# A graph attention layer: the selection matrix built on ScalarE, and exponentials read from PSUM

**Profile.** One profiled execution on the slowest core, in us unless ns is written; L12 is line 12 of the kernel. 1 busy time (PEld: TensorE's weight loads), 2 busy tenths in 40 slices (PEclk: granted clock), 3 DMA queues, 4 the chain that ended last, 5 costly groups with the idle time before them and its releaser, 6 DMA issues.

```text
span 5176.7 us, 88866 instructions
## 1 busy us (share of the span) xinstructions
PE 2983.2 (58%) x17001; PEld 2661.1 (51%) x17002; DVE 3795.6 (73%) x8860; ACT 1637.7 (32%) x4136; POOL 3381.6 (65%) x3288
## 2 busy tenths in 40 slices
PE   0212546666666666666666666666666666666640
PEld 0212335555556655556555555555556565555540
DVE  9999986666666666666666666666666666666668
ACT  7785432222222222222222222222222222222225
POOL 0000027777777777777777777777777777777755
PEclk9556877777777777777777777777777777777755
DMA  0000223333333333333333333333333333333363
GB/s 34 0 0 22 85 68 100 100 99 99 100 99 99 99 100 98 99 99 100 99 100 99 99 99 99 100 99 101 100 101 99 99 99 98 99 100 99 99 68 85
DMA packets 208263, 458.72 MB, mean 89 GB/s; under 512 B 53994, under 2 KB 104678, under 8 KB 208102
## 3 DMA queue, kind: packets, MB, share of 16 engines
q0 software_dynamic: 154752, 422.78, 29.3%
q1 hardware_dynamic: 53478, 35.58, 2.3%
HBM read 438.90 MB, written 19.25 MB: 89 GB/s over the span
## 4 chain that ended last, share of the span: by engine, by line
POOL 24%; issue 24%; DVE 23%; DMA 23%; PE 3%; DVEq 2%; ACT 1%; POOLq 1%; SPq 0%; ACTq 0%
POOL kv L387 24%; DMA kv<-kv_rows,ring 22%; DVE keys L720 5%; DVE keys L721 4%; DVE acc L877 4%; DVE wgt L869 2%; PE psum L642 1%; DVE att L862 1%; DVE att L857 1%; PE psum L652 1%; DVE keys L966 1%; DVE keys L736 1%; DVE keys L737 1%; DVE keys L953 1%; PE psum L586 1%
## 5 line engine op out<-in xcount | busy, mean ns | idle before, releaser
L387 POOL DMA_INDIRECT kv<-kv_rows,ring x3224 | 3270.6, 1014 | 1250.3 <-issue 923.1
L642 PE MATMUL psum<-q_nodes,onehotT 128*128 x6448 | 1276.4, 359 | 1494.9 <-ACT onehotT L507 1490.6
L642 PEld LDWEIGHTS psum<-q_nodes,onehotT 128*128 128x128 f32 x6448 | 1079.1, 253 | 1685.1 <-issue 1685.1
L853 DVE TENSOR_TENSOR prod<-kv,psum 128x512 f32<-128x512 f32 x806 | 553.9, 687 | 1188.1 <-DMA kv<-kv_rows,ring 1131.7
L652 PE MATMUL psum<-wgt,onehot 128*128 128x136 f32 x6448 | 1328.8, 369 | 8.1 <-DVE wgt L869 8.1
L652 PEld LDWEIGHTS psum<-wgt,onehot 128*128 128x128 f32 x6448 | 1197.3, 269 | 9.0 <-DVE wgt L869 9.0
L501 ACT ACTIVATE wgt<-att 128x32 f32<-128x32 f32 x806 | 184.7, 229 | 3169.2 <-DVE att L862 2510.8
L877 DVE TENSOR_TENSOR acc<-acc,psum 128x136 f32 x3224 | 939.8, 291 | 124.7 <-PE psum L652 0.7
L869 DVE TENSOR_TENSOR wgt<-kv,wgt 128x512 f32<-128x512 f32 x806 | 557.5, 692 | 38.4 <-issue 35.1
L844 DVE TENSOR_TENSOR onehot<-iota,ring 128x512 bf16<-128x512 bf16 x806 | 550.8, 684 | 0.0
L857 DVE TENSOR_REDUCE att<-prod 128x32 f32<-128x512 f32 x806 | 546.9, 679 | 0.1
(11 more groups left out here) (101 smaller groups left out, 1015.7 us busy)
## 6 DMA issues: line engine op xcount, KB each, us to landing
kv<-kv_rows,ring POOLq DMA_INDIRECT x3224
kv_rows<-wgt SPq DMA_DIRECT2D x98, 128.0 KB, 1.7
kv<-in_x SPq DMA_DIRECT2D x26, 448.0 KB, 4.2
out<-keys SPq DMA_DIRECT2D x13, 448.0 KB, 3.3
acc<-in_src SPq DMA_DIRECT2D x1, 1562.5 KB, 6.9
acc<-in_dst SPq DMA_DIRECT2D x1, 781.5 KB, 9.9
acc<-in_dst SPq DMA_DIRECT2D x1, 781.0 KB, 8.4
kv<-in_x SPq DMA_DIRECT2D x2, 384.0 KB, 3.7
```

Source lines behind the costliest of these rows:

```text
L387: pool.indirect_dma_start(kv[:, j, t, :], None, kv_dram, bass.IndirectOffsetOnAxis(ap=ring[:, j, R_IDX, t:t + 1], axis=0)).then_inc(gather ...
L642: ins = pe.matmul(bank(2 + j % 2)[:, t * D:(t + 1) * D], onehotT[:, j % 2, t * P:(t + 1) * P], q_nodes[:, bass.ds(at[t], D)], start=True, ...
L853: dve.tensor_tensor(p, kv[:, j % 4, :, 0:D], ps, ALU.mult).then_inc(chain_v, 1)
```

**Old kernel.**

| | before |
|---|---|
| time, median of 3 runs | 5180.76 us (5175.96 to 5182.07) |
| span of the profiled execution | 5176.7 us |
| VectorE busy | 3795.6 us (73%) |
| GpSimd busy | 3381.6 us (65%) |
| TensorE matmul busy | 2983.2 us (58%); 64.94 us in the stretch 2500 to 2600 us, with 19 quads |
| ScalarE busy | 1637.7 us (32%) |
| ScalarE, mean of one: L494, L507, L501 | 622, 578, 229 ns |
| VectorE, mean of one: L844, L869, L853, L877 | 684, 692, 687, 291 ns |

**Task.**

```python
q = (rowEmbeds @ qTrans).reshape(e, h, hd)      # rows = src
k = (colEmbeds @ kTrans).reshape(e, h, hd)      # cols = dst
v = (colEmbeds @ vTrans).reshape(e, h, hd)
att = jnp.clip(jnp.einsum('ehd,ehd->eh', q, k), -10.0, 10.0)
expAtt = jnp.exp(att)
attNorm = jax.ops.segment_sum(expAtt, rows, num_segments=n)[rows]
att = expAtt / (attNorm + 1e-08)
res = jax.ops.segment_sum((att[:, :, None] * v).reshape(e, d), rows, num_segments=n)
# then: add the embeds, layer norm with scale and bias, add x, layer norm
```

**Modification.** The selection matrix is no longer compared on VectorE. ScalarE computes |column - node| from four passes with the node as a bias, in bf16, and then relu(1 - distance) over the quad, written in fp32. That one fp32 matrix serves the sum directly, and its transpose is now an fp32 transpose into a whole PSUM bank (one bank, where two were used in turn). The exponential is taken twice: once into PSUM, from where the weighting reads it, and once into SBUF as columns for the sum. The weighting and the accumulation of a quad now come one step earlier in the order of VectorE. The gather's indices and the node numbers are separate tiles.

```diff
             def copy_ring(q, j, gathers):
                 if gathers is not None:
                     act.wait_ge(gathered[j], gathers)
-                    act.wait_ge(oh_ready, q - 3)
-                act.activation(ring[:, j, :, :], quad_columns(q), ACT.Copy).then_inc(ring_ready, 1)
-
-            def expand(q, j, first2):
-
-                act.wait_ge(oh_ready, q + 1)
-                if not first2:
-                    act.wait_ge(seg_ready, q - 1)
-                act.activation(onehot32[:, j % 2, :], onehot[:, j % 4, :], ACT.Copy).then_inc(oh32_ready, 1)
+                act.activation(ring_loc[:, j, :], quad_columns(tiles_i, q), ACT.Copy, scale=-1.0)
+                act.activation(ring_idx[:, j, :], quad_columns(idx_i, q), ACT.Copy).then_inc(ring_ready, 1)
+
+            def onehots(q, j, first):
+
+                act.wait_ge(ring_ready, q + 1)
+                if not isinstance(q, int) or q:
+                    act.wait_ge(oh_ready, q)
+                for t in range(G):
+                    ins = act.activation(distance[:, t * P:(t + 1) * P], iota16[:, :], ACT.Abs, scale=1.0,
+                                         bias=ring_loc[:, j % 4, t:t + 1])
+                ins.then_inc(near_ready, 1)
+                if not first:
+                    act.wait_ge(seg_ready, q - 3)
+                act.wait_ge(near_ready, q + 1)
+                act.activation(onehot[:, j % 4, :], distance[:, :], ACT.Relu, scale=-1.0, bias=1.0).then_inc(oh_ready, 1)
 
             def exps(q, j, first2):
                 act.wait_ge(att_done, q + 1)
+                act.activation(W_BANK, att[:, j % 2, :], ACT.Exp).then_inc(exp_ready, 1)
                 if not first2:
                     act.wait_ge(seg_ready, q - 1)
                 a = att[:, j % 2, :].rearrange("p (g h) -> p g h", g=G)
-                act.activation(wgt[:, j % 2, :, D:WD], a, ACT.Exp).then_inc(exp_ready, 1)
+                act.activation(wgt[:, j % 2, :, D:WD], a, ACT.Exp).then_inc(cols_ready, 1)
 
             def move_T(q, j, first2):
                 act.wait_ge(t_ready, q + 1)
                 if not first2:
                     act.wait_ge(q_ready, q - 1)
-                act.activation(onehotT[:, j % 2, :], bank(j % 2)[:, 0:CH // 2].bitcast(bf16), ACT.Copy).then_inc(ohT_ready, 1)
+                act.activation(onehotT[:, j % 2, :], T_BANK, ACT.Copy).then_inc(ohT_ready, 1)
 
             for q in range(4):
                 copy_ring(q, q, None)
             act.wait_ge(decoded, 2)
-            for q in range(3):
-                move_T(q, q, q < 2)
+            onehots(0, 0, True)
+            onehots(1, 1, True)
+            move_T(0, 0, True)
+            onehots(2, 2, True)
+            move_T(1, 1, True)
             exps(0, 0, True)
 
             def steps(i, first):
                 for j in range(4):
                     s = i * 4 + j
+                    if has(s + 2):
+                        move_T(s + 2, j + 2, False)
+                    if has(s + 1):
+                        exps(s + 1, j + 1, first and j == 0)
                     if has(s + 4):
                         copy_ring(s + 4, j, i * (16 * G) + 16 * G)
-                    if has(s):
-                        expand(s, j, first and j < 2)
-                    if has(s + 1):
-                        exps(s + 1, j + 1, first and j == 0)
                     if has(s + 3):
-                        move_T(s + 3, j + 3, False)
+                        onehots(s + 3, j + 3, first and j == 0)
 
...
-            def transposes(q, j, first2):
+            def transposes(q, j, first):
                 pe.wait_ge(oh_ready, q + 1)
-                if not first2:
-                    pe.wait_ge(ohT_ready, q - 1)
+                if not first:
+                    pe.wait_ge(ohT_ready, q)
                 for t in range(G):
-                    ins = pe.transpose(bank(j % 2)[:, t * P // 2:(t + 1) * P // 2].bitcast(bf16),
-                                       onehot[:, j % 4, t * P:(t + 1) * P], ident16[:, :])
+                    ins = pe.transpose(T_BANK[:, t * P:(t + 1) * P], onehot[:, j % 4, t * P:(t + 1) * P], ident[:, :])
                 ins.then_inc(t_ready, 1)
 
...
             def segment_sum(q, j, first2):
+                pe.wait_ge(cols_ready, q + 1)
                 pe.wait_ge(w_done, q + 1)
-                pe.wait_ge(oh32_ready, q + 1)
                 if not first2:
                     pe.wait_ge(acc_done, (q - 1) * G)
                 for t in range(G):
-                    ins = pe.matmul(seg(j, t), onehot32[:, j % 2, t * P:(t + 1) * P], wgt[:, j % 2, t, :], start=True, stop=True)
+                    ins = pe.matmul(seg(j, t), onehot[:, j % 4, t * P:(t + 1) * P], wgt[:, j % 2, t, :], start=True, stop=True)
                 ins.then_inc(seg_ready, 1)
 
...
                 for j in range(4):
                     s = i * 4 + j
+                    if has(s):
+                        segment_sum(s, j, first and j < 2)
                     if has(s + 2):
                         gather_q(s + 2, j + 2, later[j], False)
                     if has(s + 3):
                         transposes(s + 3, j + 3, False)
-                    if has(s - 1) and not (first and j == 0):
-                        segment_sum(s - 1, j + 3, first and j <= 2)
 
...
-            def onehots(q, j, first):
-                dve.wait_ge(ring_ready, q + 1)
-                if not first:
-                    dve.wait_ge(t_ready, q - 3)
-                    dve.wait_ge(oh32_ready, q - 3)
-                oh = onehot[:, j % 4, :].rearrange("p (g n) -> p g n", g=G)
-                dve.tensor_tensor(oh, iota16[:, :].unsqueeze(1).to_broadcast([P, G, P]),
-                                  ring[:, j % 4, R_LOC, :].unsqueeze(2).to_broadcast([P, G, P]), ALU.is_equal
-                                  ).then_inc(oh_ready, 1)
-
...
-                e = wgt[:, j % 2, :, D:WD].unsqueeze(3).to_broadcast([P, G, H, HD])
+                e = W_BANK.rearrange("p (g h) -> p g h", g=G).unsqueeze(3).to_broadcast([P, G, H, HD])
                 dve.tensor_tensor(w, v, e, ALU.mult).then_inc(w_done, 1)
 
...
                     s = i * 4 + j
-                    old = has(s - 2) and not (first and j < 2)
+                    old = has(s - 1) and not (first and j == 0)
                     new = has(s + 1)
-                    if has(s - 1) and not (first and j == 0):
-                        weight(s - 1, j + 3)
-                    if has(s + 3):
-                        onehots(s + 3, j + 3, first and j == 0)
+                    if has(s):
+                        weight(s, j)
                     if j == 0:
-                        start = 0 if first else i * 4 - 2
-                        packed = packed_blocks(ET.DVE, start, 2 if first else sum(has(start + n) for n in range(4)))
+                        start = 0 if first else i * 4 - 1
+                        packed = packed_blocks(ET.DVE, start, 3 if first else sum(has(start + n) for n in range(4)))
                     if old:
-                        at = places(packed[j - 2 if first else j], WD)
+                        at = places(packed[j - 1 if first else j], WD)
+
+                    def add(t):
+                        if old:
+                            accumulate(s - 1, j + 3, t, at, first and j == 1)
+
+                    add(0)
+                    add(1)
                     if new:
                         products(s + 1, j + 1, (i + (j + 1) // 4) * (16 * G) + 16 * G)
-
-                    def add(t):
-                        if old:
-                            accumulate(s - 2, j + 2, t, at, first and j == 2)
-
-                    add(0)
-                    if new:
                         reduce_heads(s + 1, j + 1)
-                    add(1)
-                    if new:
                         clip(s + 1, j + 1)
                     add(2)
                     add(3)
 
```

More of the change, by code:

```diff
@@ L81, in build @@
         wgt = sb("wgt", [P, 2, G, WD], f32)
-        onehot = sb("onehot", [P, 4, G * P], bf16)
-        onehot32 = sb("onehot32", [P, 2, G * P], f32)
+        onehot = sb("onehot", [P, 4, G * P], f32)
+        distance = sb("distance", [P, G * P], bf16)
         onehotT = sb("onehotT", [P, 2, G * P], f32)
         att = sb("att", [P, 2, G * H], f32)
-        ring = sb("ring", [P, 4, 2, G], i32)
+        ring_idx = sb("ring_idx", [P, 4, G], i32)
+        ring_loc = sb("ring_loc", [P, 4, G], f32)
         ident = sb("ident", [P, P], f32)
-        ident16 = sb("ident16", [P, P], bf16)
         iota16 = sb("iota16", [P, P], bf16)
@@ L106, in build @@
         kv_out_buf = wgt[:, :, :, :].rearrange("p a b c -> p (a b c)")[:, 0:2 * KV].rearrange("p (s c) -> p s c", s=2)
-        cnt = onehot32[:, 1, 0:NB + 1]
-        thr = onehot32[:, 1, P:P + NB + 1]
+        cnt = onehot[:, 1, 0:NB + 1]
+        thr = onehot[:, 1, P:P + NB + 1]
         cnt_i = prod[:, P:2 * P].bitcast(i32)
@@ L112, in build @@
             keys[:, SIDE - QUADS:SIDE].bitcast(i32),
```

(30 more changed lines are left out.)

**Effect.** New time over old: 0.9576, so faster.

The changed kernel takes 4960.56 us (median, 4958.89 to 4963.12) against 5181.41 us before, a ratio of 0.9576 (95% interval 0.9563 to 0.959): 221 us less. The prediction was 4,968 us, between 4,945 and 5,050.

A forecast was written before the change was run, and what follows sets the result against it. The prediction took GpSimd's gather issues to bound the kernel: 5,181 us less 219 us from shorter issues gives 4,962, plus a few microseconds for fp32 transposes and hand-offs, so 4,968 us, between 4,945 and 5,050.

The forecast's parts named there:

- GpSimd's issues set the pace: Edge loop of 806 quads: 3,224 back-to-back gather issues, 1.31 us each with its gap, 5.26 us a quad.
- All issues fall to the median of before: Gather issues on GpSimd: mean falls from 1,014 to 946 ns, 219 us less over 3,224 issues.
- The change takes both causes away: Issues lengthened by VectorE: comparison leaves VectorE, weighting reads one input from PSUM, so no long issues remain.
- What is added fits beside it: Edge loop: added work stays off the path if within 5.0 us a quad; ScalarE about 3 us.
- The few microseconds that I gave back: Allowance added to the 4,962 us sum for fp32 transposes and new hand-offs, giving 4,968 us.
- TensorE rises from 3.4 to 3.8 us a quad: Edge loop: four fp32 transposes at 371 ns against 277 ns lift TensorE's work to about 3.8 us a quad.
- The way to the other side: Exponential-to-copy loop without slack between quads: 5.4 us at the lower clock, 113 us longer, ending at 5,294 us; slower 0.06.

**Why the prediction was right.**

The main cause of the 221 us: in the kernel before, GpSimd issues 3,224 gathers back to back and sets the pace, and an issue that begins while VectorE is in a tensor_tensor (an elementwise operation on two tensors) with both inputs in SBUF, more than about 0.04 us after it, is held: its usual 0.947 us run only from about 0.13 us before that instruction's end. The kernel had two such instructions for each quad of four gathers, the comparison and the weighting. After the change none is left, and the issues take 3053.3 us in place of 3270.6 us, 217 of the 220 us by which the span fell. With a tensor_tensor of 512 columns added to the changed kernel, the time was 4957.4 us when one input was in PSUM and 5035.8 us when both were in SBUF.

- **GpSimd's issues set the pace.** Predicted at 1.31 us an issue with its gap. Right: in every kernel of this study the time followed the busy time of the issues within 9 us (against the changed kernel, with the comparison alone back on VectorE: 92 us more of issues, 84 us more of time; with the weighting reading SBUF as well: 180.5 and 176; with the weighting alone reading SBUF, and an instruction of 0.68 us ahead of it: 83.5 and 79). Between 1,000 and 4,600 us no gap between issues of before or of after was over 0.306 us.
- **All issues fall to the median of before.** The sum (1,014 - 946) ns x 3,224 = 219 us was right: the mean became 947 ns.
- **The change takes both causes away.** It does, but their prices do not add. With the comparison back on VectorE, having the weighting read SBUF as well took the time from 5044.9 to 5136.6 us, so it costs 92 us; with the comparison gone, the same edit left it at 4960.3 us. Without the comparison the weighting begins within 0.56 us of the start of an issue (194 of 200 in 1,000 us) and ends before the next, so it has nothing to hold; with a VectorE instruction of 0.68 us put ahead of it, which by itself cost nothing, it cost 79 us. The reading of the exponentials from PSUM therefore gives nothing in the finished kernel; it only makes it independent of where the weighting falls. The second exponential serves that reading alone; a kernel without it was not run. With both parts undone the kernel took 5136.6 us, 42 us less than the 5178.6 us of the kernel before beside it, and 37 us of these are again shorter issues (3233.8 us against 3270.6); which of the other parts of the change brings them is open.
- **What is added fits beside it.** Right for ScalarE. Its work is 2.9 us a quad (587 us in 1,000 us of 4.99 us a quad); I had said about 3. The few microseconds that I gave back for fp32 transposes and hand-offs were not needed: the result is 7 us below the prediction.
- **TensorE rises from 3.4 to 3.8 us a quad.** Wrong in size and direction: it is 3.3 us (659.89 us in 1,000 us x 4.99 us). The fp32 transpose has a mean of 327 ns, not the 371 ns that I took from the sort. The granted clock of the stretch from 2,000 to 3,000 us rose from 0.76 to 0.82, and the means of the other matmuls fell from 359 and 369 ns to 331 and 344 ns. As TensorE is not what sets the pace, this moved nothing. The 0.82 lies between the two levels of 1.2 and 2.4 GHz, as the loop holds stretches of both: the eight query matmuls of a quad took 1.91 us from 4,200.84 us of the trace of after, at a granted clock of 0.50, and 1.15 us from 4,210.95 us, at 1.00.
- **The way to the other side**, a loop of exponential, selection matrix, transposes and copy of 5.4 us a quad, did not come about: the quad takes 4.99 us, the issues' own pace, and in mid-loop no engine lengthened the gaps between them.

The Trainium skill, "SBUF — State Buffer", section "Who interferes with whom", says that a VectorE instruction with two SBUF inputs contends with a GpSimd instruction that reads SBUF, and that one with at most one SBUF input, outside VectorE's two-port modes, does not. The issue has its row numbers in an SBUF tile, and the runs agree: 1.086 us against 0.948 us for issues that began inside otherwise equal instructions.

**What to carry to other kernels.**

When GpSimd's indirect DMAs set the pace, look at the distribution of their durations and not only at the mean: a median of 946 ns under a mean of 1,014 ns says that some are held, and the timeline says by what. Moving one of a tensor_tensor's two inputs to PSUM, or the instruction to ScalarE, took the hold away here, while 0.68 us more of VectorE work a quad with an input in PSUM cost nothing. Such a hold depends on where instructions fall against each other, so undoing one part of a change can cost nothing in one schedule and 92 us in another; test it in more than one schedule before calling it useless.

**What the runs showed of the hardware.**

The hold is sharp. With the start of an issue taken against that of the VectorE instruction with both inputs in SBUF, issues that began 0.06 to 0.50 us inside it took 0.947 us plus what was left of it less 0.11 to 0.13 us (between 2,500 and 3,500 us, 106 issues inside the weighting that another instruction had shifted, and 106 inside the instruction added with both inputs in SBUF). Between 1,000 and 4,600 us, no issue of any of the eight kernels that began elsewhere took over 0.964 us, so an instruction begun after the issue did not lengthen it at all. So the issue seems to need what such an instruction holds only at its beginning; that is an inference from the durations.

It also goes the other way, and briefly. In the trace of before, 23 weightings that began 0.04 us or less ahead of an issue or within 0.02 us behind its start took 0.71 to 0.76 us in place of 0.68, and those issues took 0.94 to 0.95 us; weightings begun later behind an issue took 0.68 to 0.70 us. The Trainium skill, "SBUF — State Buffer", section "Summary: rules for kernel authors", says that when VectorE has two SBUF inputs and the GpSimd instruction reads SBUF, the second to issue is blocked fully until the first has finished. The issue does not keep a tensor_tensor out for its whole 0.95 us here; for this pair the measurement decides.

The short clip on VectorE (fp32, one input, 128x32, in SBUF) ends with the issue when it begins about 0.51 to 0.73 us into it. In the trace of before, 88 clips that began 0.1 to 0.5 us into an issue took 0.18 us or less. The timeline of after:

```profile
3000.59 0.95 POOL L386 DMA_INDIRECT kv<-kv_rows,ring_idx  x1 [0.30 <-issue]
3001.12 0.42 DVE L860 TENSOR_SCALAR att<-att 128x32 f32<-128x32 f32 x1
```

The clip begins 0.53 us into the issue and both end at 3001.54. Of 200 clips between 2,500 and 3,500 us, 126 took over 0.22 us, and 125 of these ended within 0.02 us of an issue's end; the others took about 0.18 us. The mean clip went from 231 to 295 ns by the change, which lengthened nothing on GpSimd. The Trainium skill, "VectorE: DVE Perf Modes", section "Mode 2×_2P — use both read ports for one tensor", says that an fp32 instruction with a single input in SBUF can use both read and both write ports; that it is held where a tensor_tensor is not agrees with that, though no run here shows which ports it used.
